# Query features on two row tiles of 64 rows, and an output projection in a single bank

**Trace summary.** One profiled execution on the slowest core, in us unless ns is written; L12 is line 12 of the kernel. 1 busy time (PEld: TensorE's weight loads), 2 busy tenths in 40 slices (PEclk: granted clock), 3 DMA queues, 4 the chain that ended last, 5 costly groups with the idle time before them and its releaser, 6 DMA issues.

```text
span 2954.8 us, 57477 instructions; the slowest of 8 cores (2823.3 to 2954.8 us)
## 1 busy us (share of the span) xinstructions
PE 2843.3 (96%) x18008; PEld 1556.2 (53%) x18338; DVE 1543.6 (52%) x3099; ACT 1215.4 (41%) x2117; POOL 558.5 (19%) x306
## 2 busy tenths in 40 slices
PE   4999999989999999699999999998999999999999
PEld 2666666667777777344444444443444444444443
DVE  5666666456666766656554555556333333333332
ACT  2777777777777777444444444442000000000000
POOL 1111111014444444410000000002111111111120
PEclk9999999999999999999999999999998888888888
DMA  9766555557888886965624443557554343434342
GB/s 204 200 141 147 150 137 123 119 141 196 218 214 217 219 222 197 215 142 137 143 86 118 118 115 93 130 135 200 177 172 157 128 157 128 158 127 159 126 162 80
DMA packets 349663, 458.63 MB, mean 155 GB/s; under 512 B 210352, under 2 KB 282304, under 8 KB 337088
## 3 DMA queue, kind: packets, MB, share of 16 engines
q1 hardware_dynamic: 327568, 395.41, 47.9%
q0 software_dynamic: 12592, 25.97, 6.2%
q10 hardware_dynamic: 9216, 33.56, 2.8%
HBM read 249.64 MB, written 180.36 MB: 146 GB/s over the span
## 4 chain that ended last, share of the span: by engine, by line
PE 94%; issue 2%; DVE 2%; DMA 2%; ACT 1%; SPq 0%; DVEq 0%; ACTq 0%; POOLq 0%
PE pc L1341 22%; PE pc L1270 13%; PE pc L1386 13%; PE pc L1396 13%; PE pc L1288 7%; PE pc L1262 7%; PE pa L1396 4%; PE pf L1187 4%; PE pa L1341 4%; PE pf L1143 3%; PE pa L1207 2%; PE pa L1163 2%; ACT arena L535 1%; DMA arena<-w,idxw 0%; DMA arena<-arena 0%
## 5 line engine op out<-in xcount | busy, mean ns | idle before, releaser
L535 ACT ACTIVATE arena<-pf 128x512 bf16<-128x512 f32 x1024 | 601.3, 595 | 261.0 <-PE pf L1187 148.2
L1341 PE MATMUL pc<-arena 128*128 128x512 bf16 x3010 | 682.1, 380 | 17.3 <-DMA arena<-w,idxh 12.7
L1341 PEld LDWEIGHTS pc<-arena 128*128 128x128 bf16 x3072 | 300.7, 98 | 378.2 <-issue 18.0
L1270 PE MATMUL pc<-arena 128*128 128x256 bf16 x3584 | 464.2, 273 | 36.9 <-DMA arena<-arena 33.5
L1090 DVE SCALAR_TENSOR_TENSOR arena<-pc,arena 128x512 f32<-128x512 f32 x192 | 132.8, 692 | 531.9 <-PE pc L1386 341.6
L1386 PE MATMUL pc<-arena 128*128 128x512 bf16 x1505 | 396.3, 424 | 8.8 <-DVE arena L1090 6.3
L1270 PEld LDWEIGHTS pc<-arena 128*128 128x128 bf16 x3584 | 349.7, 98 | 98.7 <-issue 35.0
L1396 PE MATMUL pc<-arena 128*128 128x512 bf16 x1506 | 394.2, 422 | 5.1 <-DMA arena<-w,idxw 2.3
L995 DVE SCALAR_TENSOR_TENSOR arena<-pc,arena 128x512 bf16<-128x512 f32 x256 | 176.8, 691 | 285.1 <-ACT arena L628 161.9
L1557 POOL TENSOR_TENSOR arena<-arena,ctxT 128x1024 f32<-128x1024 f32 x64 | 158.3, 2493 | 718.2 <-DMA arena<-x1scr 718.2
L1386 PEld LDWEIGHTS pc<-arena 128*128 128x128 bf16 x1536 | 163.3, 106 | 231.3 <-issue 187.0
(11 more groups left out here) (106 smaller groups left out, 2861.4 us busy)
## 6 DMA issues: line engine op xcount, KB each, us to landing
arena<-x SPq DMA_DIRECT2D x64, 1024.0 KB, 7.0
hscr<-arena SPq DMA_DIRECT2D x128, 512.0 KB, 3.3
arena<-hscr SPq DMA_DIRECT2D x64, 1024.0 KB, 6.7
x1scr<-arena SPq DMA_DIRECT2D x32, 1024.0 KB, 5.8
out<-arena ACTq DMA_DIRECT2D x64, 512.0 KB, 5.9
arena<-x1scr SPq DMA_DIRECT2D x31, 1024.0 KB, 10.5
xqscr<-arena SPq DMA_DIRECT2D x16, 1792.0 KB, 8.8
arena<-xqscr SPq DMA_DIRECT2D x16, 1792.0 KB, 12.1
```

The costliest lines, as they stand in the source:

```text
L535: act.activation(qk[f % 4][:, h * 512:h * 512 + 512], PF[:, h * 512:h * 512 + 512], AF.Exp).then_inc(s_exp, 1)
L1270: i_m = pe.matmul(bank[:, jj * 256:(jj + 1) * 256], wt[:, dc, c:c + 128], xt[:, dc, :], start=(first and dc == 0 and jj == 0), stop=(dc == ...
L1341: i_m = pe.matmul(bank, wt[:, dc, :], mv[:, dc, :], start=(first and dc == 0), stop=(dc == 3), skip_group_check=True)
```

**Timings so far.**

- time, median of 3 runs: 2828.72 us
- profiled execution, slowest core: span 2954.8 us
- cores 0 to 3 in it: 2945.1 to 2954.8 us, clock 0.943 to 0.948
- cores 4 to 7 in it: 2823.3 to 2829.0 us, clock 0.992 to 0.994
- TensorE busy (page, slowest core): 2843.3 us, 96%
- VectorE busy: 1543.6 us, 52%
- ScalarE busy: 1215.4 us, 41%

**Task.**

```python
b, n, H, DH, F = 8, 8192, 16, 64, 256          # one b per core
y = layernorm(x)
q, k, v = [(y @ W + b).reshape(b, n, H, DH) for W, b in ((Wq, bq), (Wk, bk), (Wv, bv))]
q_prime = exp(einsum('bnhd,df->bnhf', q, wq_feat))
k_prime = exp(einsum('bnhd,df->bnhf', k, wk_feat))
D_inv   = 1.0 / (einsum('bnhf,bhf->bnh', q_prime, k_prime.sum(axis=1)) + 1e-06)
context = einsum('bnhf,bnhd->bhfd', k_prime, v)
out = einsum('bnhf,bhfd,bnh->bnhd', q_prime, context, D_inv)
x = x + out.reshape(b, n, 1024) @ Wproj + bproj
y = layernorm(x)
e = argmax(y.mean(axis=1) @ Wr + br)            # one of 8 experts per sequence
x = x + relu(y @ W1[e] + b1[e]) @ W2[e] + b2[e] # 1024 -> 4096 -> 1024
```

**Modification.** Query features are called once per pair of heads, in even slots. Each call makes four matmuls of 64 rows, rows 0 to 63 for the first head and 64 to 127 for the second, alternating, each head in a bank of its own. The banks form a ring of three: the two of `pf`, and CY[1], which the output projection gives up. All quarters of the output projection go to CX[1]; a quarter starts once the residual of the quarter before has been added. In PLAN_P the third quarter is no longer split, so that each quarter has two slots and two free slots follow; VectorE does the third residual one step earlier.

```diff
+    QF = [PF[:, 0:512], PF[:, 512:1024], CY[1]]
...
     PLAN_P = [(0, 0, 4), (0, 4, 8), None, None, (1, 0, 4), (1, 4, 8), None, None,
-              (2, 0, 4), (2, 4, 6), None, (2, 6, 8), (3, 0, 4), (3, 4, 8), None, None]
+              (2, 0, 4), (2, 4, 8), None, None, (3, 0, 4), (3, 4, 8), None, None]
...
-            act.activation(qk[f % 4][:, h * 512:h * 512 + 512], PF[:, h * 512:h * 512 + 512],
-                           AF.Exp).then_inc(s_exp, 1)
+            src = PF[:, h * 512:h * 512 + 512] if f < FB else QF[hf % 3]
+            act.activation(qk[f % 4][:, h * 512:h * 512 + 512], src, AF.Exp).then_inc(s_exp, 1)
...
-            dve.scalar_tensor_tensor(dst, (CX if half == 0 else CY)[1], 1.0, dst,
+            dve.scalar_tensor_tensor(dst, CX[1], 1.0, dst,
                                      ALU.mult, ALU.add).then_inc(s_res, 1)
...
-                if proj and i in (0, 2, 5, 6):
-                    residual(u_p, {0: 0, 2: 1, 5: 2, 6: 3}[i])
+                if proj and i in (0, 2, 4, 6):
+                    residual(u_p, {0: 0, 2: 1, 4: 2, 6: 3}[i])
...
-        def feat_q(hf):
-            f, par = hf // 2, hf % 2
+        def feat_q(f):
             u, p = (f - FB) // 8, f % 8
             g = u // 2
-            if p % 2 == 0 and par == 0:
+            if p % 2 == 0:
...
             if f == FB:
                 pe.wait_ge(s_pconst, 32)
-            pe.wait_ge(s_exp, hf - 1)
+                pe.wait_ge(s_c12[1], 2 * NG)
+            pe.wait_ge(s_exp, 2 * f - 1)
+            t0 = (u % 2) * 256
             for c in range(2):
-                t0 = (u % 2) * 256
-                i_f = pe.matmul(PF[:, par * 512 + c * 256:par * 512 + c * 256 + 256],
-                                wqf[:, par * 256 + c * 128:par * 256 + c * 128 + 128],
-                                KT[g % 2][:, p, t0:t0 + 256], start=True, stop=True)
-            i_f.then_inc(s_ft, 1)
+                for par in range(2):
+                    r = slice(64 * par, 64 * par + 64)
+                    i_f = pe.matmul(QF[(2 * f + par) % 3][:, c * 256:c * 256 + 256],
+                                    wqf[r, par * 256 + c * 128:par * 256 + c * 128 + 128],
+                                    KT[g % 2][r, p, t0:t0 + 256], start=True, stop=True,
+                                    skip_group_check=True)
+                    if c == 1:
+                        i_f.then_inc(s_ft, 1)
...
-            if n < 2 and lo == 0:
+            if n == 0 and lo == 0:
                 pe.wait_ge(s_wp, 16)
                 pe.wait_ge(s_c21[1], 2 * NG)
-                pe.wait_ge(s_c12[1], 2 * NG)
             elif lo == 0:
-                pe.wait_ge(s_res, n - 1)
+                pe.wait_ge(s_res, n)
             for dc in range(lo, hi):
-                i_p = pe.matmul((CX if half == 0 else CY)[1],
+                i_p = pe.matmul(CX[1],
...
-                elif 2 * FB <= hf < 4 * FB:
-                    feat_q(hf)
+                elif k % 2 == 0 and 2 * FB <= hf < 4 * FB:
+                    feat_q(hf // 2)
```

**After the run.** Change in run time: +0.67%.

The changed kernel takes 2849.78 us (median of five) against 2828.73 us for the kernel before, measured beside it; the ratio of the two is 1.0067, with a 95% interval of 1.0052 to 1.0082. In the profiled execution its cores took 2836.5 to 2846.3 us at clocks of 0.991 to 0.994.

The account below looks back on a forecast made before the run. The prediction took TensorE as the bound (busy 534.65 of 536.00 us): 56 us saved by overlap, less 11 us of waits and 26 us of array changes, 19 us saved, from 2828.7 to about 2810 us, 8 in 10 between 2782 and 2850.

Parts of the forecast that it names:

- the charge for each change of the array between 128 and 64 rows: At the feature matmuls, twice per pair of heads, 512 times: an estimated 0.05 us each, 26 us added.
- this wait: Slots 10 and 11: the attention waits for the quotient; about 0.35 us new per stage, 11 us over 32 stages.
- a second link: After that attention, the next projection quarter waits for the residual of 0.68 us; counted within the 11 us.
- The overlap: Feature matmuls of two heads side by side: 256 calls take 0.22 us instead of 0.44, at most 56 us removed.
- The prediction's own sum: Whole kernel: 56 us less 11 less 26, 19 us saved, from 2828.7 to about 2810 us.
- The sentence on the way to a slower kernel: Each row tile change exposes a whole 0.10 us load, 51 us; with 11 us waits, about 2835 us; chance of slower 0.27.
- a weight load that nothing hid: TensorE, 1162.12 to 1162.22: an unhidden load takes about 0.10 us before its matmul, the upper end for each array change.

**Why the prediction was wrong.**

It forecast 2810 us, 19 us faster, within 2782 to 2850. The kernel takes 2849.78 us, 20 us slower by ratio 1.0067. The time lies 0.2 us inside the range only because the range reached far past the kernel before; the direction is wrong.

The main cause of the loss is the output projection: with its part of the change alone the kernel took 2849.31 us, as much as with all of it. The row tiles, which were to pay for it, gave 5 us. Between the forecast and the measured time lie 40 us. The step that failed by most is a term of the sum, the charge for each change of the array between 128 and 64 rows: 26 us forecast, 51 us measured. The second is the last two stages of the second part, where the prediction put no cost of their own: 8 us.

- **The third quarter made whole, 12 to 13 us.** With two banks and features as before, and only the order of the projection changed, the kernel took 2840 to 2842 us against 2827 to 2830. The half quarter in slot 11 had covered VectorE's quotient, for which the attention of that slot waits. Without it the third quarter lasts 4.71 us instead of 4.27, in each of some 30 stages. The prediction had named this wait and put it at 0.35 us per stage, 11 us: this step held, with 0.44 us measured. It charged it to the single bank, but it comes with two banks as well. It named as a second link that the next quarter would wait for the residual. That did not happen in these stages: with the single bank and with two, a stage took the same 19.29 to 19.30 us.
- **The single bank in the last two stages, about 8 us.** The prediction left this out; it carried its estimate from the full stages over 32 stages alike. In the last two, no features and no query projection stand in the free slots. So each of the last six quarters waits 1.01 us for the residual before it, and they follow each other every 2.90 us instead of 1.73. The two stages took 21.66 us on core 4 instead of 13.42. With two banks there again, the projection part alone went from 2849.31 us back to 2840 to 2843.

**The overlap and its price.** The prediction took away 56 us because the two heads run side by side. They do: matmuls of 64 rows start in pairs at 1014.38 and at 1014.50. It then charged 0.05 us for each change of the array between 128 and 64 rows, 26 us. This term was too small by half: each change costs about 0.10 us, 0.20 for a call, 51 us for 512. This was measured by itself: with 64 rows for one head at a time, where nothing overlaps, the kernel took 2921.25 us, 91 us longer for about 1024 changes, some 0.09 each. In its timeline the attention takes 0.34 us to the next start in place of 0.25, and the features 0.32 to 0.33 in place of 0.22. The Trainium skill, page "TensorEngine Tiling (Array Packing)", section "Key Properties", says that changing the tiling mode drains TensorE. The added 0.10 us at each change fits that; no row shows the drain itself. So of 0.22 us saved per call 0.02 is left. With all 128 rows in the same calls a stage took 19.29 us, with row tiles 19.12: 5 us in total.

**The sum as measured.** The prediction's own sum with the measured terms, 56 us less 51 and less 12 to 13, gives 2836 us; the 8 us of the last two stages make it 2844. Falls of the clock on the slowest core bring most of the rest. In stages 64 and 65, where TensorE waits for the quotient, the changed kernel's core 7 was granted half speed twice, and once more in stage 66. Busy time and clock by stretch of that core:

```profile
1203.40:1206.80 3.40, 1.74 (x27) 1.01 (x24) 1.66 (x4) 2.25 (x5) 1.98 (x1) 1.00 0.38 132
1206.80:1210.20 3.40, 3.40 (x12) 1.20 (x9) 0.00 (x0) 1.08 (x2) 3.40 (x3) 0.50 0.78 166
```

Eight projection matmuls from 1206.94 then lasted until 1210.27, 3.33 us for 1.72. Stages 64 and 65 took 20.74 and 19.63 us on core 7, against 19.11 and 18.05 on core 4, which kept its clock; stages 66 and 67 took 23.03 against 21.66. These are 4.6 us of the 5.6 by which core 7 (2846.3 us) ended after core 4 (2840.7). On the other side, the gap between the last quarter and the feed-forward product shrank on core 4 from 24.35 to 19.81 us, which gives part of the loss back there, but on core 7 only from 21.26 to 20.54. From trace to trace core 7 grew by 23.0 us: 2.7 before the first projection quarter, where cores of every kernel differ by up to 6 us, 7.2 in stages 36 to 63, 3.0 in stages 64 and 65, 9.6 in stages 66 and 67, less 0.7 in that gap, and 1.1 behind it.

**The other side, as forecast.** The sentence on the way to a slower kernel said that each change would expose 0.10 us and gave 2835 us. Its mechanism is the one that came; the last two stages and the clock are what it lacked.

**Where the 0.10 us came from.** The prediction took it from a weight load that nothing hid, from 1162.12 to 1162.22, and the estimate put half of it. That load was hidden: the two feature matmuls ahead of it start at 1162.01 and the next matmul at 1162.22, 0.22 us apart, as where the features stand elsewhere in that kernel. The row ahead, timeline of core 4, kernel before:

```profile
1162.01 0.38 PE L1187 MATMUL pf<-arena,wqf_s 128*128 128x256 bf16 x2
```

So the row gave no price for a change of the array, neither the half nor the whole. That the whole row is also the measured 0.10 us is luck.

**What to carry to other kernels.**

A row tile among matmuls of the whole array pays only for what it saves beyond two changes of the array, here 0.20 us: two pairs of 256 columns saved 0.22 us and left 0.02. By these numbers more such pairs between two changes would pay, as far as the banks allow it; this was not tried here. Before work is moved out of a slot, see what wait it covers there; and where a buffer is given up because other work fills the gap, price the first and last stages by themselves, where that work is missing.

**What the runs showed that was not expected.**

- The kernels with row tiles lose their clock more easily in the lightly loaded stages. In stages 64 and 65 it fell to half (1.2 GHz) on five of the six cores whose starts can be read in full in the changed kernel, and it also fell there with two banks in the last two stages and with 64 rows for one head at a time. In the projection part alone, the order alone and the full-row version it fell on none of them in these stages. Before the fall shown above, TensorE had been busy for 1.74 of 3.40 us, and no wait was longer than 1.66 us. A fall cost 1.4 to 1.7 us of a stage. Why it comes with row tiles and not without them was not tried.
- With the single bank the clock could also fall in stages 66 and 67, to 25.56 us for 21.66, on some cores and not on others of the same run. In the changed kernel with two banks there it fell on cores 2 and 3 as well (17.4 to 17.5 us for 13.65), so a second bank does not rule it out.
- The time lost at a change of the array does not show as idle time. With 64 rows for one head at a time TensorE counts as busy for 534.02 of 536.00 us, as before (534.65), though a stage takes 21.85 us instead of 18.86. Only the distance between starts tells.
- The first matmuls of both row tiles start within 10 ns of each other, though each has its own weight load at the same time; inside the row-tiled call nothing is lost, only at its two ends.
